# Graph network in one kernel: edge lists loaded first, edge tables begun in the first normalization, and loop limits of the dense stage read one turn ahead

## The edit

Three things are changed. SP issues the three edge lists ahead of x. The first part of the edge tables (the six GpSimd constants, VectorE's work up to L345, TensorE's nine transposes) is moved out of dense_graph to the head of the first normalization's block: VectorE does it ahead of the statistics, TensorE ahead of the first tile. Banks 0 to 2 hold the transposed tables until dense_graph reads them, so the normalization has five banks instead of eight. In the loop each engine holds the limits in a pair of registers and reads the next window's pair at the end of the present one; the shift of key_iota waits for the key comparisons (hot_key) instead of for the multiplies (hot_dve), and its end is waited for by the next key comparison, instead of at the window's end; one matmul of two columns opens a bank and signals the window before. In TensorE's written order the marks' transposes come ahead of the second low-rank product.

```diff
-def norm_and_turn(nc, name, src, dst, out, stat, eps_col, ident, ps, lo=None, src_in=None, consts=None, beside=None):
+def norm_and_turn(nc, name, src, dst, out, stat, eps_col, ident, ps, lo=None, src_in=None, consts=None, beside=None, banks=range(BANKS)):
...
         @block.vector
         def _(dve):
             n = [0]
+            if "vector_first" in beside:
+                beside["vector_first"](dve)
...
             if consts:
                 pe.wait_ge(*consts)
+            if "tensor_first" in beside:
+                beside["tensor_first"](pe)
             for g, (t, h) in enumerate(groups):
                 if h == 0:
                     pe.wait_ge(normed, t + 1)
-                if g >= BANKS:
-                    pe.wait_ge(hi_out, g - BANKS + 1)
+                if g >= len(banks):
+                    pe.wait_ge(hi_out, g - len(banks) + 1)
...
+def edge_rows(nc, dve, low, tab):
+
+    raw, row, srcf, dstf, hi, dlim = low["raw"], low["row"], tab["srcf"], tab["dstf"], tab["hi"], tab["dlim"]
+    dve.wait_ge(low["edges_in"], 48)
+    nc.vector.tensor_copy(srcf[:], raw[:, 0])
+    nc.vector.tensor_copy(dstf[:], raw[:, 1]).then_inc(tab["split"], 1)
+    dve.wait_ge(tab["split"], 1)
+    nc.vector.tensor_scalar(hi[:, 0], srcf[:], float(NT), None, ALU.is_ge).then_inc(tab["split"], 1)
+    for t in range(2, T):
+        dve.wait_ge(tab["split"], t)
+        nc.vector.scalar_tensor_tensor(hi[:, (t + 1) % 2], srcf[:], float(NT * t), hi[:, t % 2],
+                                       ALU.is_ge, ALU.add).then_inc(tab["split"], 1)
+    dve.wait_ge(tab["split"], T)
+    tile = hi[:, 0]
+    nc.vector.scalar_tensor_tensor(row[:, 0], tile, -float(NT), srcf[:], ALU.mult, ALU.add)
+    nc.vector.tensor_reduce(dlim[:, 0], dstf[:], AX.X, ALU.min)
+    nc.vector.tensor_reduce(dlim[:, 1], dstf[:], AX.X, ALU.max)
+    nc.vector.scalar_tensor_tensor(row[:, 1], tile, float(N), dstf[:], ALU.mult, ALU.add).then_inc(tab["rows_ready"], 1)
+
+
+def edge_columns(nc, pe, low, tab, ident, ps):
+
+    pe.wait_ge(tab["rows_ready"], 1)
+    pe.wait_ge(low["edges_in"], 48)
+    for i in range(3):
+        for j in range(EG):
+            last = nc.tensor.transpose(ps[:EPC, i, j * EROWS:(j + 1) * EROWS], low["row"][:, i, j, :], ident[:EROWS, :EROWS])
+    last.then_inc(tab["cols_ready"], 1)
...
-        def each_window(eng, w, begun, work):
-
-            first, end = limits(eng, w)
-            with eng.Fori(first, end, GR) as ch:
+        def bounds(eng, name):
+
+            pair = [eng.alloc_register(name + n) for n in ("_first", "_end")]
+            set_bounds(eng, pair, 0)
+            return pair
+
+        def set_bounds(eng, pair, w):
+
+            for r, value in zip(pair, limits(eng, w)):
+                eng.reg_mov(r, value)
+
+        def each_window(eng, w, pair, begun, work):
+
+            with eng.Fori(eng.snap(pair[0], min_val=0, max_val=NC_E - 1), eng.snap(pair[1], min_val=1, max_val=NC_E), GR) as ch:
                 work(ch, count(eng, begun))
                 eng.reg_add(begun, begun, 1)
+            set_bounds(eng, pair, w + 1)
...
+            pair = bounds(dve, "bounds_dve")
+            shifts = counter(dve, "shifts")
+            dve.sem_inc(moved, 1)
...
+                    if h == 0:
+                        dve.wait_ge(moved, dve.snap(shifts, min_val=0, max_val=NWIN) + 1)
                     nc.vector.tensor_tensor(pairs(G[:, h, :, :]), for_each_chunk(key_iota[:].rearrange("p a w -> p (a w)"), T * WIN // 2),
-                                            pair_for_all(key[:, h], T * WIN // 2), ALU.is_equal)
+                                            pair_for_all(key[:, h], T * WIN // 2), ALU.is_equal).then_inc(hot_key, 1)
...
             with dve.Fori(0, NWIN) as w:
-                each_window(dve, w, begun, one_hots)
-                dve.wait_ge(hot_dve, count(dve, begun) * 2 + 2)
+                each_window(dve, w, pair, begun, one_hots)
+                dve.wait_ge(hot_key, count(dve, begun) * 2)
                 nc.vector.tensor_scalar(key_iota[:], key_iota[:], float(WIN), None, ALU.add).then_inc(moved, 1)
-                dve.wait_ge(moved, w + 1)
+                dve.reg_add(shifts, shifts, 1)
...
-            low_rank(1)
             pe.wait_ge(marks_ready, 1)
             for i in range(2):
                 last = nc.tensor.transpose(ps[:NWIN, 3, i * 128:i * 128 + EROWS], mark[:, i], ident[:EROWS, :EROWS])
             last.then_inc(lim_T, 1)
+            low_rank(1)
...
                     pe.wait_ge(win_out, w + 1)
-                    nc.tensor.matmul(ps[:, 5 + half, :], zero_b[:, 0:128], zero_b[:], start=True, stop=True)
-                    each_window(pe, w, begun, windows(5 + half))
-                    nc.tensor.matmul(ps[:, 5 + half, 0:2], zero_b[:, 0:128], zero_b[:, 0:2], start=False, stop=True,
-                                     skip_group_check=True).then_inc(win_done, 1)
+                    nc.tensor.matmul(ps[:, 5 + half, 0:2], zero_b[:, 0:128], zero_b[:, 0:2], start=True, stop=True).then_inc(win_done, 1)
+                    each_window(pe, w, pair, begun, windows(5 + half))
+            nc.tensor.matmul(ps[:, 7, 0:2], zero_b[:, 0:128], zero_b[:, 0:2], start=True, stop=True).then_inc(win_done, 1)
...
             def copy_out(w, bank):
-                act.wait_ge(win_done, w + 1)
+                act.wait_ge(win_done, w + 2)
...
                         def load(sp):
+                            load_edges(sp, ins, low)
                             for i in range(T // 2):
...
-                            load_graph_inputs(sp, ins, low)
+                            load_graph_weights(sp, ins, low)
...
                         norm_and_turn(nc, "ln0", X, XN, XT, stat, eps[:NT, 0:1], ident, ps, src_in=x_in, consts=(made, 2),
-                                      beside={"sync": load, "gpsimd": constants})
-                    dense_graph(nc, low, cst, XT, MT, CT, ps)
+                                      beside={"sync": load, "gpsimd": constants, "vector_first": lambda dve: edge_rows(nc, dve, low, tab),
+                                              "tensor_first": lambda pe: edge_columns(nc, pe, low, tab, ident, ps)},
+                                      banks=(3, 4, 5, 6, 7))
+                    dense_graph(nc, low, tab, cst, XT, MT, CT, ps)
```

More of the change, by code:

```diff
@@ L105, in place @@
             return (tensor[:, 3 * h:3 * h + 3, t * NT:(t + 1) * NT],
-                    ps[:, g % BANKS, 0:3 * NT].rearrange("p (j n) -> p j n", j=3))
+                    ps[:, banks[g % len(banks)], 0:3 * NT].rearrange("p (j n) -> p j n", j=3))
         @block.vector
@@ L213, in load_graph_inputs, with edge_tables, sb @@
     sp.dma_start(g["b2"], ins["L0_gnn_b2"].partition_broadcast(NT)).then_inc(g["w2_in"], 16)
-def dense_graph(nc, low, cst, XT, MT, CT, ps):
-    HALF_GR, GR = 4, 8
+HALF_GR, GR = 4, 8
+def edge_tables(nc, c, low):
+    def sb(name, shape, dt=F32):
+        return c.enter_context(nc.sbuf_tensor("g_" + name, shape, dt))
+    tab = {"dstf": sb("dstf", [EROWS, EG, EPC]), "srcf": sb("srcf", [EROWS, EG, EPC]), "hi": sb("hi", [EROWS, 2, EG, EPC]),
+           "dlim": sb("dlim", [EROWS, 2, EG]), "lo_iota": sb("lo_iota", [EPC, 128], I16), "key_iota": sb("key_iota", [EPC, T, WIN], I16),
+           "win_start": sb("win_start", [EPC, NWIN]), "chunk_no": sb("chunk_no", [EROWS, EG]), "zero_b": sb("zero_b", [EPC, 512], BF16)}
+    tab.update({n: new_sem(nc, c, "g_" + n) for n in ("iotas", "split", "rows_ready", "cols_ready")})
+    return tab
@@ new lines, in edge_constants @@
+def edge_constants(nc, tab, ones):
+    nc.gpsimd.memset(ones[:], 1.0).then_inc(tab["iotas"], 1)
+    nc.gpsimd.iota(tab["lo_iota"][:], [[1, 128]], base=0, channel_multiplier=0).then_inc(tab["iotas"], 1)
+    nc.gpsimd.iota(tab["key_iota"][:], [[N, T], [1, WIN]], base=0, channel_multiplier=0).then_inc(tab["iotas"], 1)
+    nc.gpsimd.iota(tab["win_start"][:], [[WIN, NWIN]], base=0, channel_multiplier=0,
+                   allow_small_or_imprecise_dtypes=True).then_inc(tab["iotas"], 1)
+    nc.gpsimd.iota(tab["chunk_no"][:], [[EROWS, EG]], base=0, channel_multiplier=1,
+                   allow_small_or_imprecise_dtypes=True).then_inc(tab["iotas"], 1)
+    nc.gpsimd.memset(tab["zero_b"][:], 0.0).then_inc(tab["iotas"], 1)
@@ L219, in dense_graph @@
+def edge_columns(nc, pe, low, tab, ident, ps):
[5 more added lines that the diff above has]
+    last.then_inc(tab["cols_ready"], 1)
+def dense_graph(nc, low, tab, cst, XT, MT, CT, ps):
     PACK = 512
@@ L227, in dense_graph @@
         ident = cst["ident"]
[L228 to L231, removed]
+        dlim, lo_iota, key_iota, win_start, chunk_no, zero_b = (
+            tab[n] for n in ("dlim", "lo_iota", "key_iota", "win_start", "chunk_no", "zero_b"))
+        cols_ready, rows_ready = tab["cols_ready"], tab["rows_ready"]
         edge = sb("edge", [EPC, 5, NC_E + GR])
@@ L310, in _ @@
             begun = counter(pool, "begun_pool")
+            pair = bounds(pool, "bounds_pool")
```

(13 more changed lines are left out.)

38 lines of the change are left out of this document (14 added, 24 removed).

## The computation

```python
h = relu(x @ Wd + bd) @ Wu + bu + x
deg = segment_sum(ew, col) + 1.0            # 1250 nodes
norm = rsqrt(deg)[row] * ew * rsqrt(deg)[col]
agg = segment_sum(norm[:, None] * (h @ W)[row], col)
x = x + _L0_gnn_ref(_layernorm(x), edge_index, edge_weight, ...)
```

## Baseline

| | |
|---|---|
| median of three timed runs | 1803.55 us (1792.58 to 1804.47) |
| the profiled execution, its own time | 1812.21 us |
| its span, first to last instruction | 1811.0 us |
| mean granted clock of TensorE | 0.923 |
| head: up to the first matmul of the loop | 59.69 us |
| the loop over 50 windows, first to last matmul | 59.69 to 307.3 us |

### One profiled run, no edit

One profiled execution on the slowest core, in us unless ns is written; L12 is line 12 of the kernel. 1 busy time (PEld: TensorE's weight loads), 2 busy tenths in 40 slices (PEclk: granted clock), 3 DMA queues, 4 the chain that ended last, 5 costly groups with the idle time before them and its releaser, 6 DMA issues. The chain is left out here.

```text
span 1811.0 us, 24872 instructions
## 1 busy us (share of the span) xinstructions
PE 1465.1 (81%) x8595; PEld 1141.0 (63%) x8596; DVE 1044.4 (58%) x1865; ACT 517.6 (29%) x1225; POOL 219.9 (12%) x328
## 2 busy tenths in 40 slices
PE   4777777899387737962888887999959899999997
PEld 2566666675184315532777774555537898988887
DVE  6677667446741136998999987431164453264254
ACT  2466665000211104101555552220021222132122
POOL 0122221030202000000000005000008201111200
PEclk9999999899757977985999998999979999999999
DMA  5000001002536962320122101100012100000011
GB/s 146 0 0 0 0 0 38 6 9 87 205 99 245 389 216 96 66 60 0 40 45 57 29 14 63 28 1 0 0 20 61 36 10 27 27 18 10 27 43 44
DMA packets 77519, 102.48 MB, mean 57 GB/s; under 512 B 33042, under 2 KB 57743, under 8 KB 76311
## 3 DMA queue, kind: packets, MB, share of 16 engines
q1 hardware_dynamic: 75386, 93.13, 17.3%
q0 software_dynamic: 1280, 6.29, 1.0%
q10 hardware_dynamic: 770, 1.92, 0.4%
HBM read 90.33 MB, written 11.01 MB: 56 GB/s over the span
## 5 line engine op out<-in xcount | busy, mean ns | idle before, releaser
L1380 PE MATMUL ps<-B,gat_room 125*125 125x97 f32 x1600 | 197.1, 280 | 84.3 <-DVE gat_room L1340 84.3
L1380 PEld LDWEIGHTS ps<-B,gat_room 125*125 125x125 f32 x1600 | 184.5, 192 | 97.3 <-DVE gat_room L1340 94.9
L460 PE MATMUL ps<-gat_room,g_A 125*128 125x250 bf16 x1600 | 181.5, 271 | 56.8 <-ACT g_A L501 56.8
L460 PEld LDWEIGHTS ps<-gat_room,g_A 125*128 125x128 bf16 x1600 | 152.3, 98 | 87.3 <-ACT g_A L501 71.8
L501 ACT ACTIVATE g_A<-g_A,g_act_edges 125x128 bf16<-125x128 bf16 x400 | 127.7, 390 | 87.2 <-DVE g_A L392 87.1
L1144 DVE CUSTOM_DVE_ANT_0 g_junk<-g_srow,MN 125x1250 bf16<-125x1250 f32 x90 | 138.2, 1536 | 5.2 <-DMA g_srow<-ald 2.4
L1335 ACT ACTIVATE gat_room<-gat_room,g_scol 125x1250 f32<-125x1250 f32 x80 | 106.9, 1338 | 104.5 <-DVE gat_room L1329 104.5
L1329 DVE SCALAR_TENSOR_TENSOR gat_room<-g_ab,g_scol 125x1250 f32<-125x1250 f32 x80 | 120.5, 1508 | 3.6 <-PE ps L1380 3.1
L1340 DVE SCALAR_TENSOR_TENSOR gat_room<-gat_room,CT 125x1250 f32<-125x1250 f32 x80 | 116.2, 1452 | 1.3 <-ACT gat_room L1335 1.3
L392 DVE TENSOR_TENSOR g_A<-g_lo_iota,g_mine 125x512 bf16<-125x512 int16 x100 | 42.1, 421 | 73.1 <-issue 68.3
L1722 POOL CAST a_wh<-a_raw 128x768 fp32r<-128x768 f32 x24 | 23.7, 986 | 485.4 <-PE ps L1752 250.7
(11 more groups left out here) (347 smaller groups left out, 2932.6 us busy)
## 6 DMA issues: line engine op xcount, KB each, us to landing
expert_w<-in_L_ffn_wo_dram SPq DMA_DIRECT2D x14, 1152.0 KB, 14.1
expert_w<-in_L_ffn_wi_dram SPq DMA_DIRECT2D x10, 1152.0 KB, 13.2
g_ab<-abd SPq DMA_DIRECT2D x9, 1093.8 KB
gat_room<-in_L_ffn_wi_dram SPq DMA_DIRECT2D x6, 1152.0 KB, 15.7
g_srow<-ald SPq DMA_DIRECT2D x9, 546.9 KB
c_fold_w<-in_L_gnn_W_dram SPq DMA_DIRECT2D x12, 384.0 KB, 4.4
gat_room<-in_L_gnn_W_dram SPq DMA_DIRECT2D x4, 1152.0 KB, 6.8
a_raw<-in_L_ffn_Wqk_dram SPq DMA_DIRECT2D x12, 384.0 KB, 3.5
```

The source lines that it names most:

```text
L460: last = nc.tensor.matmul(sums[:, off:off + T * WIN], A[:, h, i, g, :], G[:, h, g, :], start=False, stop=True, skip_group_check=True)
L1380: last = nc.tensor.matmul(ps[:NT, bank, at:at + C + 1], P[:, i % PR, t * NT:(t + 1) * NT], hx[:, s, h, :], start=(s == 0 and t % GO == 0), ...
```

## On the chip

The edit saved 2.7% of the run time.

The changed kernel takes 1756.37 us, the median of four runs (1752.17 to 1765.0), against 1804.01 (1792.58 to 1813.62): a ratio of 0.9729, 95% interval 0.9679 to 0.978. The forecast was 1760. The profiled execution took 1765.0 us, 47.2 less than that of before.

What follows compares the result with a forecast made beforehand. The prediction took a chain between engines, with VectorE's sequencer steps as its gap, to bound the dense loop. 41 us from 48 turns plus 2 from the head, off the 1803.55 us median, gave 1760 us, range 1742 to 1784.

Steps and rivals of the forecast that it cites:

- The bound and the gap: Dense loop: no engine is full; VectorE's sequencer steps after the shift leave 1.42 us idle in each 4.96 us turn.
- The turn: Dense loop: with limits read ahead of the shift, a turn falls from 4.96 to 4.1 us, bounds 3.95 to 4.35.
- what follows the shift: VectorE's sequencer in the loop: register addition 0.1, outer branch 0.3 and loop entry 0.4 us before the next turn.
- (a): VectorE's limits load waits until the engine is empty: a turn of 4.85 us, 1796 us in all; chance 0.13.
- (b): VectorE's register work vanishes and TensorE's use of the slot bounds the loop: turn 3.77 us, 1744 in all; chance 0.15.
- (c): TensorE loses its clock in the denser loop and the kernel gets slower, 1829 us at a 0.55 share; chance 0.04.
- GpSimd's copies: Loop: copies beside VectorE's work take 0.64 us instead of 0.19, done before they are due; VectorE loses nothing.
- The 18 us estimated from the Trainium skill: Loop: counter-estimate, not adopted, that VectorE stands still for two 0.19 us GpSimd copies a turn, leaving 1778 us.
- The head: Before the loop: first normalization 4.1 us later, dense stage 6.0 us shorter, net -1.9 us, bounds -5 and +1.
- The dense stage: Ahead of the loop: TensorE's waits of 3.62 and 0.60 us and nine transposes (1.76) go, 6.0 us in all.
- the term for five banks: First normalization: with five banks instead of eight, some three groups of ScalarE's copies cost 0.25 us each, 0.8 us.
- The sum: Whole kernel: 41 us from the loop plus 2 from the head, 43 us off: 1769 profiled, 1760 by the median.

Runs made afterwards that it cites:

- the unrolled kernel: The changed kernel with VectorE's loop over windows unrolled by five: 1750.64 us, a mean turn of 3.90 us.
- the limits between the halves: The changed kernel with VectorE's next pair of limits read between the two halves of a turn: 1748.91 us, a turn of 3.82 us.
- the fastest version: The changed kernel with limits read between the halves on VectorE and TensorE, and TensorE's matmuls that need no ScalarE tile done first: 1745.04 us.
- the late copy: The changed kernel with a spare GpSimd copy ahead of the second half's key copy, so that the key copy ends later: 1762.73 us.
- the limits at the head: The changed kernel with VectorE alone reading its limits at the window's head again, the shift's wait left at the next key comparison: 1752.26 us.

## Afterwards

### Why the prediction was right, step by step

**The bound and the gap** were read rightly: undoing VectorE's loop alone brings the old turn back (4.97), the "issue" ahead of L392 is what shrank, and a load put back behind the shift comes out as idle time in full.

**The turn, 4.10 forecast, 3.98 measured.** Up to the shift the steps came out as priced: load at 2.35 us into the turn (forecast 2.4), shift at 83.51 - 80.20 = 3.31 (forecast 3.29). The mis-sized term is what follows the shift: register addition 0.1, outer branch 0.3, loop entry 0.4, together 0.8 by the old spacing. It took 0.66: addition and branch together 0.28 (83.54 to 83.81), since the outer loop's counter is counted in one step with the shifts, and the entry 0.36 (83.81 to 84.17). Over 48 turns the 0.12 between 4.10 and 3.98 makes most of the 6.5 us between the forecast 41 and the 47.5 measured.

**Rivals.** (a), the load not hidden, did not happen: 82.6 lies ahead of the multiplies. The load put back behind the shift shows what it would have cost: 0.72 us a turn, about the 0.75 that (a) had. (b), 3.77, is not where this kernel stands, but it is the next floor: three of five unrolled turns come within 0.08 us of it, and the limits between the halves within 0.1. (c) did not happen, clock 1.00 with TensorE busy for 91% here and 100% in the fastest version.

**GpSimd's copies** beside VectorE's instructions cost VectorE little. The comparison takes 674 ns in the mean, and 672 in the fastest version, where every key copy lies against VectorE's work and takes GpSimd 513 ns in the mean instead of 411. With the late copy L446 of the first half starts while the copy has some 0.17 us to go (84.30 and 84.32): it takes 453 ns in the mean, against 425 in the changed kernel with no copy beside it. The 18 us estimated from the Trainium skill ("SBUF — State Buffer", section "Who interferes with whom"), by which a VectorE instruction with two SBUF inputs that starts second would stand still meanwhile, did not appear: 0.03 us in place of 0.17, and the measurement decides against it for these copies. Where GpSimd starts second, the trace agrees: the key copy of 82.23 takes 0.64 us instead of 0.19 and ends at 82.87, 0.05 us behind the comparison that it started in.

**The head, -1.9 forecast, -3.1 measured.** Edges landed at 5.92 (6.3), statistics began at 13.46 (13.9) and waited for x no more, as said. Normalizing ended at 30.60 instead of 28.02, +2.6 (+3.3), ScalarE's copies took 8.93 instead of 7.58, +1.35 (+0.8): together +3.9 where +4.1 was forecast. The dense stage lost 7.1 instead of 6.0. The missing 1.1 is the product for wr: 2.75 us at granted 1.00, where before it took 3.87 us in a stretch at 0.72, behind TensorE's wait of 3.62 us. A wait taken from TensorE gave back its clock as well, which the sum did not have. The kernel with the old head shows it again: 3.61 us at 0.76, behind a wait of 3.55, against 2.75 us in every kernel with the new head.

The +3.9 is luck in part. The statistics and normalizing came 0.7 us earlier than forecast, and the term for five banks was too small by 0.55: six of ScalarE's copies, not three, follow TensorE's pace of 0.63 us a group (29.90 to 33.02), until its transposes come 0.11 us apart instead of 0.21. A single start also carries scatter: in the nine other profiles with the same head and order of loads the first L442 stands between 52.61 and 55.35, so of the head's 3.1 us a microsecond or more is uncertain.

**The sum.** 43 forecast, 50.6 measured up to the next block. Against the profiled run of before the forecast was 1769; it came out at 1765.0, with 3.4 us of scatter on it.

### What to carry to other kernels

Where the profile puts an engine's idle time down to "issue", list the steps of its sequencer in order and ask which of them could stand where the engine still has instructions queued; a register load from memory with its decoding, 0.6 to 0.7 us here, is the first to move, and any one way of moving it gives most of the gain. Then price what stays behind the last queued instruction, and work out the next bound before adding a second edit: here the way from 4.96 to 3.98 was worth 47 us, to 3.70 another 13, and then VectorE and TensorE wait for each other over the one slot of a half. Whether a named releaser is a cause, or only the last event before a start, is tested by delaying it.

### What the runs showed of the hardware

- VectorE's sequencer reached the steps behind the multiplies 0.05 us after the end of the half's first instruction (L442 ends at 82.22, L347 starts at 82.27; 87.58 and 87.63 with the limits at the head; 80.34 and 80.39 with the limits between the halves). The first multiply waits for that instruction's semaphore, and the sequencer seems to hold there; that it can only be two instructions ahead of the engine would look the same, and the wait, which guards the multiply's input, was not taken away to tell. Either way a step is hidden only from there on, by some 1.2 us of comparison and multiplies.
- A load of a register by VectorE in the loop takes 301 to 316 ns beside queued and running instructions (changed kernel; 300 to 325 with the limits between the halves), and 299 to 319 with the engine empty (the kernel before): it is neither held back nor slowed. The first load of a run is apart, some 565 ns in all.
- The stretch behind the loop, the same in all, took 1488.7 to 1506.1 us in the profiled runs, with the mean granted clock of a run between 0.920 and 0.930; the four runs of the unrolled kernel took 1757.76 and 1757.50 at 0.920 and 0.922, and 1743.77 and 1737.79 at 0.931 and 0.933. A single time says little here; the start of the next block says more.
